# Two more tiles of tokens through the routed experts instead of the dense ones, in a fused transformer block

**Profiler page.** The page is one execution under the profiler, slowest core; times in us unless marked ns, Lnnn a source line. Parts: engine busy times, 40 slices in busy tenths (PEclk is TensorE's granted clock), DMA queues, the critical chain, the costliest instruction groups (busy, mean ns, idle before and its releaser), DMA issues.

```text
span 421.0 us, 6912 instructions
## 1 busy us (share of the span) xinstructions
PE 404.2 (96%) x2131; PEld 324.5 (77%) x2131; DVE 342.1 (81%) x738; ACT 162.1 (39%) x338; POOL 187.9 (45%) x225
## 2 busy tenths in 40 slices
PE   4999999999999999999999999999999999999996
PEld 1578888886777888888776778788878888887886
DVE  6779999889897999999999997968538638538796
ACT  2736666633424323332423431333444444432201
POOL 0055555323454656655761342353564574552301
PEclk9999999999999999999999999999999999999999
DMA  7999900243041023021023847305245246133933
GB/s 271 390 386 396 354 2 0 100 175 125 2 164 50 26 25 52 27 51 25 25 52 30 320 135 218 78 25 152 63 140 153 76 131 177 54 116 107 363 140 142
DMA packets 27090, 55.99 MB, mean 133 GB/s; under 512 B 6637, under 2 KB 7021, under 8 KB 26288
## 3 DMA queue, kind: packets, MB, share of 16 engines
q1 hardware_dynamic: 21712, 43.21, 31.2%
q0 software_dynamic: 4192, 10.26, 8.2%
q10 hardware_dynamic: 1152, 2.10, 1.3%
HBM read 40.70 MB, written 16.70 MB: 136 GB/s over the span
## 4 chain that ended last, share of the span: by engine, by line
PE 51%; DVE 28%; issue 9%; DMA 5%; ACT 4%; POOL 2%; SPq 0%; ACTq 0%; POOLq 0%; DVEq 0%
PE bank L1535 18%; DMA x_blk<-h_rows,meta_blk 4%; PE bank L1713 4%; PE bank L1779 3%; PE bank L1752 3%; PE bank L1753 3%; DVE bn L1024 2%; PE bank L1704 2%; DVE xq L1184 2%; PE bank L1788 2%; PE bank L1794 2%; PE bank L1789 2%; PE bank L1598 2%; DVE den L1165 1%; PE bank L1828 1%
## 5 line engine op out<-in xcount | busy, mean ns | idle before, releaser
L1535 PE MATMUL bank<-w_hi,hT_hi 128*128 128x512 f32 x188 | 55.2, 415 | 0.0
L1535 PE MATMUL bank<-w_lo,hT_hi 128*128 128x512 f32 x188 | 50.7, 391 | 0.1
L1535 PE MATMUL bank<-w_hi,hT_lo 128*128 128x512 f32 x188 | 50.6, 391 | 0.0
L539 POOL TENSOR_SCALAR var_eps<-mean_var 128x1 f32<-128x1 f32 x24 | 14.6, 608 | 80.0 <-DVE mean_var L1027 79.6
L1535 PEld LDWEIGHTS bank<-w_lo,hT_hi 128*128 128x128 f32 x188 | 35.2, 188 | 8.4 <-DVE w_lo L1052 0.5
L1535 PEld LDWEIGHTS bank<-w_hi,hT_lo 128*128 128x128 f32 x188 | 35.2, 188 | 8.0 <-DVE hT_lo L1048 0.4
L637 POOL DMA_INDIRECT parts<-y_blk,meta_blk x23 | 23.9, 1037 | 36.0 <-DVE y_blk L1287 32.0
L560 POOL TENSOR_TENSOR k_acc<-k_acc,k_sb 128x512 f32<-128x512 f32 x14 | 24.7, 1767 | 30.9 <-DVE k_sb L1077 30.9
L1535 PEld LDWEIGHTS bank<-w_hi,hT_hi 128*128 128x128 f32 x188 | 32.8, 189 | 6.4 <-issue 1.4
L1043 DVE SCALAR_TENSOR_TENSOR h<-h,rstd,mods 128x512 f32<-128x512 f32 x24 | 23.6, 984 | 8.8 <-POOL rstd L541 8.4
L725 ACT ACTIVATE hT_hi<-bank 128x256 fp32r<-128x256 f32 x48 | 15.6, 377 | 32.4 <-PE bank L1535 22.0
(11 more groups left out here) (231 smaller groups left out, 1010.1 us busy)
## 6 DMA issues: line engine op xcount, KB each, us to landing
xq<-x SPq DMA_DIRECT2D x18, 256.0 KB, 4.1
wmod_raw<-wmod SPq DMA_DIRECT2D x4, 1024.0 KB, 15.0
part<-parts SPq DMA_DIRECT2D x16, 256.0 KB, 5.7
out<-xq SPq DMA_DIRECT2D x15, 256.0 KB, 2.5
wmod_raw<-wmod SPq DMA_DIRECT2D x4, 512.0 KB, 5.3
wo_f<-wo SPq DMA_DIRECT2D x2, 1024.0 KB, 10.9
wa_raw<-wa SPq DMA_DIRECT2D x1, 2048.0 KB, 17.3
wb_raw<-wb SPq DMA_DIRECT2D x1, 2048.0 KB, 20.0
```

Source lines behind the costliest of these rows:

```text
L1535: last = mm(dst, part[:, cols(k)], w_of(k), start=(part is hi and w_of is w_hi_of and k == 0), stop=(part is passes[2][0] and w_of is pass ...
```

**Starting point.**

| what | value |
|---|---|
| time, median of 3 runs | 422.74 us (422.63 to 423.3) |
| the profiled execution: time, span | 422.88 us, 421.0 us |
| TensorE matmul (PE) busy | 404.2 us, 96% |
| TensorE weight load (PEld) busy | 324.5 us, 77% |
| VectorE (DVE) busy | 342.1 us, 81% |
| ScalarE (ACT) busy | 162.1 us, 39% |
| GpSimd (POOL) busy | 187.9 us, 45% |
| granted TensorE clock | 1.00 all through |
| chain that ended last | PE 51%, DVE 28%, issue 9%, DMA 5%, ACT 4%, POOL 2% |

**Reference program.**

```python
mod = (_silu(L0_c) @ L0_wmod).reshape(2, 6, 1, -1)   # sa, ca, ga, sb, cb, gb: rows of each batch
h = _layernorm(x) * (1 + ca) + sa
x = x + ga * linear_attention(h)                      # 16 heads of 32, q and k are elu + 1
h = _layernorm(x) * (1 + cb) + sb
# mixture of 8 experts, two for each token
norm = jnp.maximum(jnp.linalg.norm(h, axis=-1, keepdims=True), 1e-12)
rw, selected = jax.lax.top_k(softmax(h / norm @ router_w), 2)
combine = ...                                         # rw normalised, at the two selected experts
for e in range(8):
    out = out + combine[:, e, None] * (h @ Wa[e] @ Wb[e])   # 512 -> 128 -> 512
x = x + gb * out
```

**Patch.** Ten tiles are routed instead of eight, and six are dense: the first two tiles of batch 1 join the routed ones. With them go two more routed tiles in the straight code between the projections and the dense steps, four more blocks (27), and other places for all blocks: nine in step 12 and eighteen in step 13. The blocks are still scaled by batch 0's gate, so `finish` multiplies the sum of the two parts of tiles 8 and 9 by the ratio of the gates.

```diff
-    TG = TB
+    TG = TB + 2
...
         LOGITS = 2 * P
         TOP2 = 10
-        SLOTS = {10: ((), (), (), (0, 1)), 11: ((2,), (3, 4), (5, 6), (7, 8)), 12: ((9,), (10, 11), (12, 13), (14, 15)),
-                 13: ((16,), (17, 18), (19, 20), (21, 22))}
+        SLOTS = {12: ((), (), (), (0, 1, 2, 3, 4, 5, 6, 7, 8)),
+                 13: ((9, 10, 11), (12, 13, 14), (15, 16, 17, 18, 19), (20, 21, 22, 23, 24, 25, 26))}
         NO_SLOTS = ((), (), (), ())
...
+                    sp.dma_start(part[n][half][:], parts_t[:, half * TG + n, :]).then_inc(part_in[parts_group(n)], 16)
+
...
-            reload_x(TB)
-            reload_x(TB + 1)
             sp.wait_ge(q_mm, NT)
             sp.wait_ge(wb_kept_out, 16 * 2 * NB)
             sp.dma_start(f32(wb_hi[:]), wb_kept[0]).then_inc(wb_hi_in, 16)
+            reload_x(TG)
+            reload_x(TG + 1)
             sp.dma_start(f32(wb_lo[:]), wb_kept[1]).then_inc(wb_lo_in, 16)
-            reload_x(TB + 2)
-            sp.wait_ge(attn_mm, TG)
+            sp.wait_ge(attn_mm, TB)
             sp.dma_start(wa_f[:], chunked(wa)).then_inc(wa_in, 16)
+            reload_x(TG + 2)
             for s in range(MBLK - 1):
                 load_meta(s)
-            reload_x(TB + 3)
...
             def finish(n):
 
-                dve.wait_ge(part_in[n // 2], 64)
-                nc.vector.tensor_tensor(xq[:, n, :], xq[:, n, :], part[n][0][:], ALU.add).then_inc(half_added, 1)
-                dve.wait_ge(half_added, n + 1)
-                nc.vector.tensor_tensor(xq[:, n, :], xq[:, n, :], part[n][1][:], ALU.add).then_inc(out_ready, 1)
+                dve.wait_ge(part_in[parts_group(n)], parts_arrived(n))
+                if n < TB:
+                    nc.vector.tensor_tensor(xq[:, n, :], xq[:, n, :], part[n][0][:], ALU.add).then_inc(half_added, 1)
+                    dve.wait_ge(half_added, n + 1)
+                    nc.vector.tensor_tensor(xq[:, n, :], xq[:, n, :], part[n][1][:], ALU.add).then_inc(out_ready, 1)
+                else:
+                    added = TB + 2 * (n - TB)
+                    both = part[n][0]
+                    nc.vector.tensor_tensor(both[:], both[:], part[n][1][:], ALU.add).then_inc(half_added, 1)
+                    dve.wait_ge(half_added, added + 1)
+                    nc.vector.tensor_tensor(both[:], both[:], gate_ratio[:], ALU.mult).then_inc(half_added, 1)
+                    dve.wait_ge(half_added, added + 2)
+                    nc.vector.tensor_tensor(xq[:, n, :], xq[:, n, :], both[:], ALU.add).then_inc(out_ready, 1)
...
                 gate_ffn(i - 1)
+                if i == TG + 3:
+                    make_gate_ratio()
                 for s in d:
                     block_slot(s)
...
                 if i == 1:
                     dve.wait_ge(route_consts, ROUTE_CONSTS)
                 step(i)
 
             mask_kv(1)
...
             dve.wait_ge(ksum_ready, B)
+            normalise_q(TB)
+            choose(TB - 2)
+            add_attention(TB - 1)
+            statistics_2(TB - 1)
+            rest_of_qz(TB)
+            rest_of_m(1)
+            modulate_2(TB - 1)
+            normalise_q(TB + 1)
+            end_rows(TB - 2)
+            find_slots(TB - 2)
+            add_attention(TB)
+            statistics_2(TB)
+            rest_of_qz(TB + 1)
+            modulate_2(TB)
             normalise_q(TG)
-            choose(TG - 2)
-            add_attention(TG - 1)
-            statistics_2(TG - 1)
+            choose(TB - 1)
+            phi_q(NT - 1)
+            add_attention(TB + 1)
+            statistics_2(TB + 1)
             rest_of_qz(TG)
-            rest_of_m(1)
+            modulate_2(TB + 1)
             normalise_q(TG + 1)
+            end_rows(TB - 1)
+            find_slots(TB - 1)
             add_attention(TG)
             statistics(dense(TG), xq[:, TG, :])
             rest_of_qz(TG + 1)
+            choose(TB)
             modulate(dense(TG), xq[:, TG, :], mods[:, CB, 1, :], mods[:, SB, 1, :])
-            modulate_2(TG - 1)
-            end_rows(TG - 2)
-            find_slots(TG - 2)
+            end_rows(TB)
+            find_slots(TB)
             rest_of_hT(dense(TG))
-            phi_q(NT - 1)
             add_attention(TG + 1)
             norm_2(TG + 1, (lambda: choose(TG - 1),))
...
-            for i in range(TG - 1):
+            for i in range(TB - 1):
                 step(i)
 
-            attention(TG - 1)
...
-            transpose_qz(TG, (hT_lo_ready, NT))
+            attention(TB - 1)
+            transpose_qz(TB, (hT_lo_ready, NT))
             make_m(1)
-            positions(TG - 2)
+            positions(TB - 2)
             last_q = times_last_q()
             next(last_q)
+            attention(TB)
+            transpose_qz(TB + 1, (qzT_lo_ready, TB + 1))
+            next(last_q)
+            transpose_h2(TB - 1)
+            attention(TB + 1)
+            transpose_qz(TG, (qzT_lo_ready, TG))
+            route(TB - 1)
+            transpose_h2(TB)
             attention(TG)
+            positions(TB - 1)
             transpose_qz(TG + 1, (qzT_lo_ready, TG + 1))
-            next(last_q)
+            route(TB)
+            transpose_h2(TB + 1)
             attention(TG + 1)
+            positions(TB)
             pe.wait_ge(qzT_lo_ready, TG + 2)
             transpose_h(dense(TG))
-            transpose_h2(TG - 1)
             pe.wait_ge(router_ready, 2)
             pe.wait_ge(wa_ready, 2 * TB)
             experts_up(TG, before=lambda: route(TG - 1))

...
```

More of the change, by code:

```diff
@@ L143, in adaln_block @@
     qzT_hi, qzT_lo = stage("qzT_hi", 11, F32R), stage("qzT_lo", 12, F32R)
-    rows_last, h2T_last, t_sq_last = stage("rows_last", 3), stage("h2T_last", 4), stage("t_sq_last", 9)
+    h2T_last, t_sq_last = stage("h2T_last", 4), stage("t_sq_last", 9)
+    rows_last = [stage(f"rows_last{n}", at_row) for n, at_row in enumerate((3, 7, 8))]
     xT_blk = [stage("xT_blk0", 3), stage("xT_blk1", 4)]
@@ L150, in adaln_block @@
     ex_le = at("ex_le", [P, BLOCKS, E], F32, TAB_AT)
-    ex_start = at("ex_start", [P, BLOCKS, E], F32, TAB_AT + 768)
-    ex_more = at("ex_more", [P, E, E], F32, TAB_AT + 2 * 768)
+    ex_start = at("ex_start", [P, BLOCKS, E], F32, TAB_AT + BLOCKS * E * 4)
+    ex_more = at("ex_more", [P, E, TG], F32, TAB_AT + 2 * BLOCKS * E * 4)
+    assert (2 * BLOCKS + TG) * E * 4 <= ROW
     square = at("square", [P, C], F32, MODS_AT + (SA * B + 1) * ROW)
@@ L158, in row_at @@
         return at(name, [P, C], F32, offset)
-    part_at = [[U_AT + t * ROW for t in range(2 * KC)], [BLOCK_AT + t * ROW for t in range(6)],
-               [STAGE_AT + t * ROW for t in (3, 4)]]
+    part_at = [[U_AT + t * ROW for t in range(2 * KC)], [BLOCK_AT + t * ROW for t in range(XBLK + WBLK)],
+               [STAGE_AT + t * ROW for t in (3, 4, 5, 6, 9)]]
     part_at = [offset for region in part_at for offset in region]
@@ L164, in adaln_block @@
     q_ksum = at("q_ksum", [P, C], F32, MODS_AT + (SA * B + 0) * ROW)
+    gate_ratio = at("gate_ratio", [P, C], F32, MODS_AT + (SB * B + 0) * ROW)
     qz = at("qz", [P, C], F32, MODS_AT + (GA * B + 0) * ROW)
@@ L211, in adaln_block @@
     count_f = small("count_f", [P, 32])
-    steps_128 = small("steps_128", [P, E])
+    steps_128 = small("steps_128", [P, TG])
     base_u = small("base_u", [P, E], U32)
@@ L322, in adaln_block @@
         y_mm, y_ready = sem("y_mm"), sem("y_ready")
-        part_in = [sem(f"part_in{n}") for n in range(TG // 2)]
+        part_in = [sem(f"part_in{n}") for n in range(4)]
         router_ready = sem("router_ready")
@@ L363, in adaln_block @@
         TOP2 = 10
-        SLOTS = {10: ((), (), (), (0, 1)), 11: ((2,), (3, 4), (5, 6), (7, 8)), 12: ((9,), (10, 11), (12, 13), (14, 15)),
-                 13: ((16,), (17, 18), (19, 20), (21, 22))}
+        SLOTS = {12: ((), (), (), (0, 1, 2, 3, 4, 5, 6, 7, 8)),
+                 13: ((9, 10, 11), (12, 13, 14), (15, 16, 17, 18, 19), (20, 21, 22, 23, 24, 25, 26))}
         NO_SLOTS = ((), (), (), ())
         FIRST_STEP, LAST_STEP = min(SLOTS), max(SLOTS)
-        FINISH = {14: ((), (0, 1)), 15: ((2,), (3, 4, 5))}
+        FINISH = {14: ((), (0, 1, 2)), 15: ((3,), (4, 5, 6, 7))}
         def rounds(s, n):
@@ L382, in region, with parts_group, parts_arrived @@
             return n // TB
+        def parts_group(n):
+            return n // 2 if n < 4 else (n + 2) // 3
+        def parts_arrived(n):
+            return 2 * 16 * sum(parts_group(t) == parts_group(n) for t in range(TG))
         def rows_of(n):
-            return rows_last if n == TG - 1 else rows[n % ROWS]
+            return rows_last[n - TB + 1] if n >= TB - 1 else rows[n % ROWS]
         def h2T_of(n):
-            return h2T_last if n == TG - 1 else h2T_first
+            return h2T_last if n >= TB - 1 else h2T_first
         def dense(n):
@@ L462, in load_parts @@
                 for half in range(2):
-                    sp.dma_start(part[n][half][:], parts_t[:, half * TG + n, :]).then_inc(part_in[n // 2], 16)
```

(92 more changed lines are left out.)

**Predicted.** The prediction took TensorE to bound the dense steps and VectorE the straight code before them. Its terms, -32.2 + 16.8 + 1.5 + 9.4 + 9 = +4.5 us, gave 427.2 us, range 418 to 434.

**Outcome.** Change in run time: +4.6%.

The kernel after takes 443.0 us (median of 4 runs, 440.44 to 443.19) against 422.69 us (median of 4): a ratio of 1.0462, 95% interval 1.0428 to 1.0496, 20.3 us more. The forecast was 427.2 us with a range up to 434, so the direction held and the size didn't. The profiled execution of after is the shortest of its four: 440.44 us, span 438.7 us, 17.7 over the span of before. What follows accounts for these 17.7.

The account below looks back on a forecast made before the run.

Parts of the forecast that it names:

- two more routed tiles in the straight code: Between projections and dense steps: VectorE needs 8.4 us per added routed tile, 16.8 us, plus 1.5 us of router waits.
- Its size for one slot, 3.15 us: In rows of blocks: gathers behind scatters make a slot 6.3 / 2 = 3.15 us, 0.8 more.
- two dense steps fewer: In the dense steps on TensorE: two steps of 16.1 us each go, -32.2 us.
- the blocks: four more, and the rows: In the block stretch: four added blocks at 2.35 us each, 9.4 us, plus 9 us for blocks in a row.
- the term for blocks in a row: With nine and seven blocks in a row: gathers wait behind scatters, 0.8 us more in some eleven slots, 9 us.
- the forecast wait for the router's product: In the straight code: waits on the router's product add an estimated 1.5 us.
- Loading ten tiles of parts in place of eight fits into the last steps: At the kernel's end: loading parts for two more tiles fits into the last steps; the sum gives it no term.
- The way to a gain that was named: Whole kernel: GpSimd catches up on gathers, straight code adds no waits; -6 us, 416.7 us; chance of faster 0.24.

**Why the prediction was wrong in size.**

**Main cause.** The 27 blocks stand in two dense steps where 23 stood in four, and in a row a block takes 3.08 us and no longer 2.37. TensorE's wait for gathered rows rose from 1.1 to 14.9 us. With nothing but the 23 blocks of the kernel before crowded into two steps, that kernel rose by 12.8 us, from 423.3 to 436.1, and its wait for gathers to 12.4 us.

**Why a row is slow.** GpSimd issues a block's gather behind the scatter of an earlier block, and that scatter stands until VectorE has written its output. With the scatter issued one slot later, and nothing else changed, the kernel after went from 443.0 to 433.95 us, and six slots in a row from 18.4 to 13.9 us. The forecast had this mechanism. Its size for one slot, 3.15 us, is close to the 3.06 that these six slots took on average, but in part by luck: it divided 6.3 us by two slots, while the loop from the transposes of one block over output, scatter and gather to transposes again spans three slots and takes 8.6 us (316.31 to 324.88), 2.86 us a slot. The six slots were one of 3.37 us at the lower clock, two of 4.32 us with waits, and three of about 2.1; one of the two long ones waited for a gather that took 5.03 us to land, where the median is 3.5, and no run tells why.

The ledger of the spans, 421.0 us before and 438.7 after:

| term | forecast | measured |
|---|---|---|
| two dense steps fewer, 16.1 us each | -32.2 | -32.2 (step 14 takes 15.9 us in both kernels) |
| two more routed tiles in the straight code | +18.3 | +19.3 |
| the blocks: four more, and the rows | +18.4 | +28.7 (54.4 to 83.1) |
| steps 15 and what follows | 0 | +1.9 |
| sum | +4.5 | +17.7 |

**The step that failed** is the term for blocks in a row. The forecast put it at 9 us, "0.8 more, in some eleven of the slots", all of it gathers behind scatters. It measured 19.1 us: at 2.37 us for each of 27 blocks the stretch should hold 64.0 us of blocks, and it holds 83.1. Issuing the scatter one slot later took 8.9 us of this away (the stretch went from 115.3 to 106.4 us), so the wait that the forecast named was worth about what it said, though that is in part luck too: with 2.86 us a slot in place of 3.15 its own eleven slots would have given about 5.5 us, an estimate. The other 10.2 us come from what the sum put at nothing. Four such things show in the runs; what each costs isn't separated.

- Gathers wait for other things too. With the later scatter TensorE still waited 6.1 us for gathers, 2.55 us of it in front of the fourth block, whose gather GpSimd issued behind the norm and the sum of the dense work.
- GpSimd needs 2.6 us for a gather and a scatter (0.97 + 0.30 + 1.02 + 0.30). With the later scatter its gathers in a row were issued every 2.6 us (314.45, 317.06, 319.67), so a long row can't keep the old 2.37 us in that kernel either.
- The granted clock of the stretch fell from 1.00 to 0.97, and the mean of an up-product's matmul rose from 276 to 287 ns. In the kernel after two blocks paid for it: behind waits of 2.64 and 2.44 us their eight up-products took 1.91 and 2.05 us in place of 1.06.
- The reciprocal for the ratio of the gates holds VectorE for 3.34 us in the middle of the blocks, and TensorE waited 2.44 us for the part behind it. Left out, it gave 3.0 us by the medians, and 1.8 us on top of the later scatter, where the intervals overlap; what it costs is between 0 and 3 us.

**What was right.** The two dense steps went at about the price read from the rows, 16.1 us; two steps without blocks in the kernel with the crowded blocks took 16.3 us each, which would move 0.4 us in the ledger from one term to another. The straight code was forecast at 18.3 us and took 19.3: VectorE bounds it, with 33.2 of 38.3 us busy, and the forecast wait for the router's product is there (1.57 us at 241.2 us). TensorE pauses in it too, and its clock is granted at 0.91 over those 38.3 us, against 1.00 before; it waits there three times for VectorE's `qz`, 3.7 us in all and up to 2.3 us at once, and once 1.8 us for `xq`.

**What was wrong beside that.** "Loading ten tiles of parts in place of eight fits into the last steps": the loading does, but VectorE's additions for two more tiles don't quite. Behind step 14 TensorE now waits 0.7 us for `hT_lo` and 1.3 us for `ffn`, both of which VectorE makes between the additions; step 15 and the rest grew by 0.9 and 1.0 us.

**The way to a gain that was named**, 416.7 us if the waits for gathers fell away, needed blocks at their old price. It wouldn't have been much: 421.0 + 19.3 - 32.2 + 4 x 2.37 + 1.9 = 419.5 us of span, an estimate from the measured terms, 1.5 us less than before. Of the 32.2 us, 19.3 went to the straight code, so there was little to win, and anything above 0.06 us on each of 27 blocks turns it into a loss. With both the scatter later and the reciprocal out the kernel still took 432.2 us, 9 over before, at 2.79 us a block. With the blocks spread over three steps they cost 2.74 us each, but the end of the kernel grew by 8.3 us, as the tiles could only be finished behind the last block, and the whole stayed at 442.1 us.

**What stays open.** The profiled execution of the kernel after was the shortest of its four by 2.4 us (440.44, the others 442.85 to 443.19). The granted clock of its whole span is 0.984, that of the other three 0.977, so the longer ones ran more at the lower level; a fifth on record, which isn't in the median, took 441.88 us at 0.981. Which waits did that, no trace tells. Open too are the reciprocal's price and how the 10.2 us left with the later scatter divide.

**What to carry to other kernels.**

A unit of work has no price of its own: it was 2.4 us on average with dense products between the pairs and 3.1 us in rows, so when work is moved together, look for the longest loop through in-order queues (here scatter, gather, transposes, output) and divide it by the number of units it spans, counted from the order of issue (here three, not two). Then compare it with what the slowest queue needs for one unit (here GpSimd's 2.6 us). On a queue that serves two streams, put the one that someone waits for ahead of the one that itself waits. And count what bounds the place that work moves to: here 19.3 of the 32.2 us saved on TensorE came back on VectorE before the first block ran.

**What the runs showed that was not expected.**

- A wait of 2 to 3 us of TensorE can cost more than itself: after 2.64 us of waiting the transposes and the up-products of the next block took 1.11 and 1.91 us instead of 0.60 and 1.06, at a granted clock of 0.57 for 3.8 us. It doesn't always: after waits of 2.11 and 2.07 us in the same row the up-products took 1.06, and so they did after 2.55 us in the kernel with the later scatter.
- VectorE's reciprocal of 128x512 float32 takes 3.34 us, and the product of the same shape beside it 0.69. The Trainium skill, "VectorE: DVE Perf Modes", section "First, the fixed hardware budget", says that the reciprocal runs iterative divide operations with a repeat count of 8; the trace has the slowness, 4.8 times a product, and no run here shows the repeats.
- An edit of one index, the scatter of block s - 2 in place of s - 1, is worth 9 us of 443, with the same number of instructions on every engine.
